# Scale and shift of the second norm moved behind the turn, b2 moved to the residual, first chunk's W1 product split

**Trace summary.** The page is one execution under the profiler, slowest core; times in us unless marked ns, Lnnn a source line. Parts: engine busy times, 40 slices in busy tenths (PEclk is TensorE's granted clock), DMA queues, the critical chain, the costliest instruction groups (busy, mean ns, idle before and its releaser), DMA issues.

```text
span 102.8 us, 2051 instructions
## 1 busy us (share of the span) xinstructions
PE 97.7 (95%) x662; PEld 84.1 (82%) x662; DVE 76.6 (74%) x300; ACT 54.4 (53%) x121; POOL 66.1 (64%) x119
## 2 busy tenths in 40 slices
PE   5999999999999999999988999999999999999990
PEld 5896689696777989896968897989698988888880
DVE  5299978898999887799697949955984489807072
ACT  0612927892565274845954495469527362373600
POOL 2986496838994999588999897889789234000000
PEclk9999999999999999999999999999999999999999
DMA  1578990000000000200200020002001100020202
GB/s 29 153 226 233 258 357 26 6 0 3 0 0 0 0 13 0 102 0 0 102 0 0 6 102 0 0 23 85 0 0 64 38 0 0 10 102 0 102 26 77
DMA packets 4536, 5.51 MB, mean 54 GB/s; under 512 B 871, under 2 KB 2349, under 8 KB 4526
## 3 DMA queue, kind: packets, MB, share of 16 engines
q1 hardware_dynamic: 4108, 5.18, 15.5%
q10 hardware_dynamic: 290, 0.20, 0.8%
q0 software_dynamic: 128, 0.00, 0.1%
HBM read 3.29 MB, written 2.10 MB: 52 GB/s over the span
## 4 chain that ended last, share of the span: by engine, by line
PE 48%; POOL 24%; DVE 14%; issue 5%; ACT 5%; POOLq 0%; DVEq 0%
PE p_y L1024 16%; POOL rstd L287 8%; PE p_h L989 5%; PE p_t L873 5%; PE p_h L993 4%; PE p_h L990 4%; POOL skip_part L310 4%; ACT n L774 3%; POOL w L355 3%; POOL x_shifted L302 2%; PE p_bc L877 2%; DVE w_part L622 2%; DVE w L646 2%; DVE raw_stats L453 2%; POOL var_eps L281 2%
## 5 line engine op out<-in xcount | busy, mean ns | idle before, releaser
L799 ACT ACTIVATE h<-p_h,b_col 128x512 f32<-128x512 f32 x32 | 21.6, 687 | 24.2 <-PE p_h L993 21.3
L1024 PE MATMUL p_y<-w_sb,h 128*128 128x128 f32 x232 | 30.5, 276 | 0.0
L1024 PEld LDWEIGHTS p_y<-w_sb,h 128*128 128x128 f32 x232 | 28.2, 192 | 0.6 <-ACT h L799 0.3
L287 POOL TENSOR_TENSOR rstd<-var_eps,minus_half 128x4 f32<-128x4 f32 x16 | 16.7, 1045 | 0.3
L774 ACT ACTIVATE n<-x_sb,norm_bias,rstd 128x128 f32<-128x128 f32 x32 | 13.2, 487 | 4.4 <-POOL norm_bias L292 4.4
L989 PE MATMUL p_h<-v_hi,w_lo 128*128 128x512 f32 x28 | 12.3, 441 | 0.0
L993 PE MATMUL p_h<-v_lo,w_hi 128*128 128x512 f32 x28 | 11.1, 398 | 0.2 <-DVE v_lo L655 0.2
L990 PE MATMUL p_h<-v_hi,w_hi 128*128 128x512 f32 x28 | 11.0, 394 | 0.0
L596 DVE TENSOR_TENSOR z<-p_bc,shift_state 128x128 f32<-128x128 f32 x15 | 4.3, 286 | 8.2 <-PE p_bc L925 4.2
L355 POOL TENSOR_TENSOR w<-w_part,shift 128x512 f32<-128x512 f32 x5 | 6.4, 1289 | 4.6 <-DVE w_part L622 4.6
L319 POOL TENSOR_TENSOR skip<-skip_part,x_shifted 128x512 f32<-128x512 f32 x6 | 7.9, 1316 | 2.0 <-DVE w L646 1.3
(11 more groups left out here) (223 smaller groups left out, 203.4 us busy)
## 6 DMA issues: line engine op xcount, KB each, us to landing
x_sb<-in_x_dram SPq DMA_DIRECT2D x8, 256.0 KB, 5.0
out_dram<-y SPq DMA_DIRECT2D x7, 256.0 KB, 2.0
w_sb<-in_L_cond_W_dram SPq DMA_DIRECT2D x2, 256.0 KB, 5.2
wmod<-in_L_cond_Wm_dram SPq DMA_DIRECT2D x1, 256.0 KB, 3.4
out_dram<-y SPq DMA_DIRECT2D x4, 64.0 KB, 1.6
wmod<-in_L_cond_Wm_dram ACTq DMA_DIRECT2D x1, 128.0 KB, 2.5
wmod<-in_L_cond_Wc_dram SPq DMA_DIRECT2D x1, 128.0 KB, 3.6
cond_sb<-in_cond_dram ACTq DMA_DIRECT2D x1, 64.0 KB, 1.9
```

The lines of the kernel that those rows point to most:

```text
L287: pool.tensor_tensor(rstd[k][:, c, :], var_eps[k][:, c, :], minus_half[:, :], ALU.pow) \
L799: nc.scalar.activation(h[:, c % 2, f, :], p_h[f % 2][:, :], ACT.Gelu_apprx_tanh, bias=b1_col[:, f:f + 1]).then_inc(h_ready, 1)
L1024: ins = pe.matmul(ff_bank[:, j * D:(j + 1) * D], h[:, c % 2, f, j * NB:(j + 1) * NB], w2_sb[:, f, :], start=False, stop=ends)
```

**Timings so far.**

| what | before |
|---|---|
| time, median of three runs | 104.7 us (104.64 to 105.08) |
| the profiled execution: its own time, its span | 104.53 us, 102.8 us |
| granted TensorE clock | 1.0 over the whole span |
| busy, share of the span: TensorE, VectorE, ScalarE, GpSimd | 95%, 74%, 53%, 64% |
| busy us of VectorE and of GpSimd in 45 to 55 us | 8.85 and 8.96 of 10.00 |
| first W1 product of chunks 1 to 7 starts at (us) | 36.25, 46.02, 56.95, 66.90, 76.92, 86.14, 93.34 |
| chain that ended last, share of the span | TensorE 48%, GpSimd 24%, VectorE 14%, ScalarE 5%, issue 5% |

**Task.**

```python
mod = t @ Wm + bm
shift_a, scale_a, gate_a, shift_ff, scale_ff, gate_ff = split(mod, 6)
u = ln(x) * (1 + scale_a) + shift_a
# diagonal complex recurrence over the 32 steps: state = Lam_bar * state + B_bar u
a = 2 * real(state @ C.T) + D_diag * u
y1 = x + gate_a * a
scale_c, shift_c = split(t @ Wc + bc, 2)
v = (ln(y1) * (1 + scale_c) + shift_c) * (1 + scale_ff) + shift_ff
out = y1 + gate_ff * (gelu_tanh(v @ W1 + b1) @ W2 + b2)
```

**Patch.** For chunks 2 to 6 the normalised tile `n2` is turned as it is; the tables `scale2` and `shift2` are turned once into `scale2T` and `shift2T`, and VectorE scales the turned tile in PSUM and writes the shifted one to `v` in SBUF, from which `v_hi` and `v_lo` are made. `shift_w` of GpSimd is gone. The bias product on TensorE is gone too: `gate_ff * b2` is added to `y1` beforehand, on GpSimd for chunks 1 to 7 and on VectorE for chunk 0. Chunk 0 uses the three split products like the others, with the split of W1 placed earlier on GpSimd. D_diag is loaded as a broadcast to 128 rows instead of being spread by a product. The order of work in the loops of all engines is changed.

```diff
+            def residual_with_bias(c):
+                pool.wait_ge(ff_shift_ready, 1)
+                pool.wait_ge(y1_ready, c + 1)
+                pool.tensor_tensor(steps(y1_ff[:, c, :]), steps(y1[:, c, :]), over_steps(ff_shift), ALU.add) \
+                    .then_inc(residual_ready, 1)
...
-            def shift_w(c):
-                if c >= RING:
-                    pool.wait_ge(w_in_psum, c - RING + 1)
-                pool.wait_ge(w_part_ready, c + 1)
-                pool.tensor_tensor(steps(w[:, c % RING, :]), steps(w_part[:, c % RING, :]), over_steps(shift2), ALU.add) \
-                    .then_inc(w_ready, 1)
...
             pool.wait_ge(w_ready, 1)
+            low_w1()
             skip_tables()
             shift_x(2)
-            low_w1()
             rstd_of(0, 3)
             scale_skip(2)
             rstd_of(1, 1)
             pool.wait_ge(w_ready, 2)
             add_skip(2)
-            rstd_of(0, 4)
             shift_x(3)
             scale_skip(3)
             rstd_of(1, 2)
+            rstd_of(0, 4)
             add_skip(3)
             for i in range(1, NC):
                 if i >= 2 and i + 2 < NC:
                     scale_skip(i + 2)
                     add_skip(i + 2)
-                if i + 1 < NC - 1:
-                    shift_w(i + 1)
                 if i + 3 < NC:
                     shift_x(i + 3)
+                if i + 4 < NC:
+                    rstd_of(0, i + 4)
                 if i + 2 < NC:
                     rstd_of(1, i + 2)
-                if i + 4 < NC:
-                    rstd_of(0, i + 4)
+                residual_with_bias(i)
...
-            def scale_w(c):
-                s = c % RING
-                dve.wait_ge(n2_ready, c - EARLY + 1)
-                if c >= RING:
-                    dve.wait_ge(w_ready, c - RING + 1)
-                dve.tensor_tensor(steps(w_part[:, s, :]), steps(n2[:, s, :]), over_steps(scale2), ALU.mult) \
-                   .then_inc(w_part_ready, 1)
+            def scale_v(c):
+                dve.wait_ge(w_in_psum, c + 1)
+                if c == EARLY:
+                    dve.wait_ge(ff_tablesT_ready, 1)
+                dve.tensor_tensor(steps(p_t2[:, :]), steps(p_t2[:, :]), over_steps(scale2T), ALU.mult) \
+                   .then_inc(v_scaled, 1)
+
+            def shift_v(c):
+                dve.wait_ge(v_scaled, c - EARLY + 1)
+                dve.tensor_tensor(steps(v[:, c % 2, :]), steps(p_t2[:, :]), over_steps(shift2T), ALU.add) \
+                   .then_inc(v_ready, 1)
...
-                dve.tensor_tensor(v_lo[:, s, :], p_t2[:, :], v_hi[:, s, :].bitcast(F32), ALU.subtract) \
+                whole = p_t2[:, :] if c in direct_norm2 else v[:, c % 2, :]
+                dve.tensor_tensor(v_lo[:, s, :], whole, v_hi[:, s, :].bitcast(F32), ALU.subtract) \
                    .then_inc(v_lo_ready, 1)
 
-            def add_ff(c):
+            def gate_ff_output(c):
                 dve.wait_ge(w2_done, c + 1)
                 ff_bank = p_y[c % 2]
                 dve.tensor_tensor(steps(ff_bank[:, :]), steps(ff_bank[:, :]), over_steps(gate_ff), ALU.mult) \
                    .then_inc(gated_ff_ready, 1)
+
+            def add_residual(c):
+                dve.wait_ge(residual_ready, c + 1)
                 dve.wait_ge(gated_ff_ready, c + 1)
-                dve.tensor_tensor(y2[:, c, :], ff_bank[:, :], y1[:, c, :], ALU.add).then_inc(y2_ready, 1)
+                dve.tensor_tensor(y2[:, c, :], p_y[c % 2][:, :], y1_ff[:, c, :], ALU.add).then_inc(y2_ready, 1)
+            def first_residual():
+                dve.wait_ge(b2_landed, 16)
+                dve.wait_ge(skip_parts_ready, 1)
+                dve.tensor_tensor(ff_shift[:, :], gate_ff[:, :], b2_rows[:, :], ALU.mult).then_inc(ff_shift_ready, 1)
+                dve.wait_ge(ff_shift_ready, 1)
+                dve.tensor_tensor(steps(y1_ff[:, 0, :]), steps(y1[:, 0, :]), over_steps(ff_shift), ALU.add) \
+                   .then_inc(residual_ready, 1)
...
             scale_input(0)
             multiply_by_q()
-            raw_stats_of(0, 1, [0, 1])
+            raw_stats_of(0, 1, [0])
             state(0, 0)
-            raw_stats_of(0, 1, [2, 3])
+            raw_stats_of(0, 1, [1, 2, 3])
             state(0, 1)
...
+            low_v(0)
             scale_input(2)
-            split_b2()
             raw_stats_of(0, 3, [3])
             mean1(3)
             gate_state(1)
@@ -723,35 +729,41 @@
             scale_input(3)
             raw_stats_of(0, 4, [2, 3])
             mean1(4)
+            gate_state(2)
             low_v(1)
-            gate_state(2)
             add_state(2)
             raw2(2)
             mean2(2)
-            state(3, 0)
+            first_residual()
             for i in range(1, NC):
+                if i + 4 < NC:
+                    raw1(i + 4)
+                if i + 2 < NC:
+                    state(i + 2, 0)
+                gate_ff_output(i - 1)
+                if i + 2 < NC:
+                    state(i + 2, 1)
+                add_residual(i - 1)
+                if i + 4 < NC:
+                    mean1(i + 4)
                 if i == NC - 2:
                     scale_direct_w(NC - 1)
                     shift_direct_w(NC - 1)
-                add_ff(i - 1)
                 if i == 1:
-                    state(3, 1)
-                if i + 4 < NC:
-                    raw1(i + 4)
+                    gate_state(i + 2)
+                if i + 1 < NC - 1:
+                    scale_v(i + 1)
+                    shift_v(i + 1)
                 if i >= 2 and i + 2 < NC:
-                    state(i + 2, 0)
-                if i >= 2 and i + 2 < NC:
-                    state(i + 2, 1)
-                if i + 1 < NC - 1:
-                    scale_w(i + 1)
-                if i + 4 < NC:
-                    mean1(i + 4)
+                    gate_state(i + 2)
                 if i + 2 < NC:
-                    gate_state(i + 2)
                     add_state(i + 2)
+                if i == NC - 3:
+                    low_v(i + 1)
+                if i + 2 < NC:
                     raw2(i + 2)
                     mean2(i + 2)
-                if i + 1 < NC:
+                if i + 1 < NC and i != NC - 3:
                     low_v(i + 1)
                 if i + 3 < NC:
                     scale_input(i + 3)
@@ -777,7 +789,7 @@
 
             def norm2(c):
...
             def high_v(c):
-                act.wait_ge(w_in_psum, c + 1)
+                if c in direct_norm2:
+                    act.wait_ge(w_in_psum, c + 1)
+                else:
+                    act.wait_ge(v_ready, c - EARLY + 1)
                 if c >= RING:
                     act.wait_ge(w1_done, NF * (c - RING + 1))
-                into = v_first[:, :] if c == 0 else v_hi[:, c % RING, :]
-                nc.scalar.copy(into, p_t2[:, :]).then_inc(v_hi_ready, 1)
+                whole = p_t2[:, :] if c in direct_norm2 else v[:, c % 2, :]
+                nc.scalar.copy(v_hi[:, c % RING, :], whole).then_inc(v_hi_ready, 1)
...
             norm1(2)
-            act.wait_ge(b2_landed, 32)
-            act.wait_ge(ones_r_ready, 1)
-            nc.scalar.copy(b2_split[0:1, :], b2_rows[0:1, :])
-            nc.scalar.copy(b2_hi[32:33, :], b2_rows[32:33, :]).then_inc(b2_hi_ready, 1)
+            act.wait_ge(ff_tablesT_in_psum, 1)
+            nc.scalar.copy(scale2T[:, :], p_h[1][:, 2 * D:3 * D])
+            nc.scalar.copy(shift2T[:, :], p_h[1][:, 3 * D:4 * D]).then_inc(ff_tablesT_ready, 1)
...
-            norm1(4)
             for i in range(1, NC):
                 gelu(0, i)
                 gelu(1, i)
                 if i + 1 < NC - 1:
                     norm2(i + 1)
-                if i >= 2 and i + 3 < NC:
+                if i + 3 < NC:
                     norm1(i + 3)
                 gelu(2, i)
+                if i == NC - 3:
+                    high_v(i + 1)
                 gelu(3, i)
-                if i + 1 < NC:
+                if i + 1 < NC and i != NC - 3:
                     high_v(i + 1)
 
...
             def turn_w(c):
-                pe.wait_ge(w_ready, c + 1)
-                if c >= 1:
+                direct = c in direct_norm2
+                if direct:
+                    pe.wait_ge(w_ready, direct_norm2.index(c) + 1)
+                else:
+                    pe.wait_ge(n2_ready, c - EARLY + 1)
+                if c >= 1 and c - 1 in direct_norm2:
                     pe.wait_ge(v_hi_ready, c)
-                if c >= 2:
-                    pe.wait_ge(v_lo_ready, c - 1)
+                    pe.wait_ge(v_lo_ready, c)
+                elif c >= 1:
+                    pe.wait_ge(v_ready, c - EARLY)
                 for j in range(STEPS):
-                    last = turn(p_t2[:, j * D:(j + 1) * D], w[:, c % RING, j * D:(j + 1) * D], NB)
+                    at = slice(j * D, (j + 1) * D)
+                    src = w[:, direct_norm2.index(c), at] if direct else n2[:, c % RING, at]
```

(166 more changed lines are left out.)

**After the run.** The edit cost 3.7% of the run time.

The changed kernel takes 108.82 us (median of four runs, 108.41 to 109.0) against 104.84 us before (four runs; the 104.7 us above is the median of three of them): a ratio of 1.037, with a 95% interval of 1.033 to 1.041. The profiled execution took 108.78 us, with a span of 107.0 us against 102.8. It is slower by 4.0 us where 3.5 us of gain were forecast, and outside the forecast range.

The account below looks back on a forecast made before the run. TensorE, issuing almost without a gap from about 20 us, was taken as the bound: 104.7 - 3.9 + 1.0 = 101.8 us, less about 0.6 for earlier second norms, gave 101.2 us, range 99.7 to 103.3.

Parts of the forecast that it names:

- waited for by nobody soon: On GpSimd, the residual with bias replaces the 1.29 us shift, is as long, and no engine needs its result soon.
- the two PSUM passes: On VectorE between turn and split: two passes of about 0.69 us in place of one, at the gate pass's 695 ns pace.
- The waits for GpSimd's shift at 54 and 74 us: TensorE's waits for the shifted second norm, 0.61 us at 54.32 and a similar one at 74.04, should end: about 1.2 us.
- the forecast's way to a slower kernel: VectorE becomes the bound, v_lo about 0.9 us late in each of chunks 2 to 6, 4.5 us in all: 105.3 us; slower 0.07.
- The bias products (0.23 us per chunk): On TensorE, seven bias products of 0.23 us go, saving 1.6 us.
- The 0.6 us that were added for earlier second norms: GpSimd's queue, freed of a wait per chunk, should give about 0.6 us more by earlier second norms.
- The wait before the turn at 74 us: TensorE's gap before the turn at 74.04, through GpSimd's 1.31 us shift, taken as similar to the 0.61 us at 54.32.
- The four small bias products of the last chunk: On TensorE in the last chunk, four small bias products go, saving about 0.2 us.

**Why the prediction was wrong.**

**The step that failed** was the claim that GpSimd's residual with bias, as long as the shift that it replaces (1.29 us before, 1.28 after), is "waited for by nobody soon". In chunks 1 to 5 TensorE shows no wait that goes back to it. At the end it decided the time. The residuals of chunks 5, 6 and 7 stand in GpSimd's queue behind the last reciprocal root, so they run in a row from 87.4 to 91.2 us, just when VectorE makes the direct second norm of chunk 7, for which TensorE waits next.

**The main cause of the slowdown is that these three residuals hold up VectorE**, first by a semaphore (0.99 us) and then by blocking. The four operations of the first half of chunk 7's norm took 2.54 us beside them instead of 1.13. TensorE stood still for 3.63 us, and its granted clock then averaged 0.57 for 4 us, about 1.0 us more. With the three residuals in GpSimd's 4.3 us of idle time ahead of the root, and the norm put back ahead of chunk 5's residual on VectorE, the kernel took 104.11 us instead of 108.82: 4.7 us of the 7.6 us between forecast and result. Moving only the residuals of chunks 5 and 6 gave 105.89 us; moving only the norm gave 107.91, because it then met all three residuals and its second half took 4.10 us. With both of these moves, and the residual of chunk 7 left beside the norm, the kernel took 104.95 us. So 0.9 us of the loss (105.89 against 104.95) goes with the norm's later place in VectorE's order.

With the norm alone put back ahead, its second half shows the blocking one operation at a time: operations of about 0.29 us (1.14 us for four with nothing beside them) took 1.29, 1.36 and 1.34 us, each about as long as the residual (1.27, 1.32, 1.31 us) that had begun 0.11 to 0.13 us before it. With all three residuals moved, the statistics of chunk 7, with one input in SBUF, took 0.86 us beside a residual, no more than elsewhere. The Trainium skill, "SBUF — State Buffer", sections "Who interferes with whom" and "Summary: rules for kernel authors", says that a VectorE instruction with two inputs in SBUF contends with a GpSimd instruction that reads SBUF, and that the one that comes second stands still until the first is done. The trace agrees in these three operations.

**What the trace of before already showed.** GpSimd's load was taken as harmless once nobody waits for its result. But before the change, the scale of the second norm, two SBUF inputs, took 1032 ns on the mean and 1.53 us at 71.01 us, where a GpSimd addition of 1.27 us had begun at 70.72 us, while the gate pass of the same shape in PSUM took 695 ns. That row was the warning. The operation at 71 us, then its group, both before the change:

```profile
71.01 1.53 DVE L622 TENSOR_TENSOR w_part<-n,scale 128x512 f32<-128x512 f32 x1
...
L622 DVE TENSOR_TENSOR w_part<-n,scale 128x512 f32<-128x512 f32 x5 | 5.2, 1032 | 0.7 <-ACT n L784 0.7
```

**Right: the two PSUM passes.** Scaling and shifting behind the turn were priced at 0.69 us each and took 0.70 and 0.69. The waits for GpSimd's shift at 54 and 74 us are gone, and chunk 2 lasts 9.79 us instead of 10.93. VectorE did not become the bound, which was the forecast's way to a slower kernel: with all its passes kept, the kernel still came to 104.11 us. So the slowdown came by a way that the forecast had not priced.

**Wrong in size: the gain before the tail.** Even without the tail's loss the kernel takes 104.11 us and not 101.2. Two terms were too large, and a third is not seen.

- The bias products (0.23 us per chunk) were counted as saved. In the chunks from 2 on, the third part of W2 now follows the W1 products directly and waits for the GELU, so chunks 2 to 4 last 9.77 to 9.79 us, where chunk 3 lasted 9.70 before. With the turn of a later chunk's first norm, 0.44 us, moved into that gap in chunks 2 to 4, and only one residual left beside chunk 7's norm, they last 9.46 to 9.58 us, and the kernel takes 104.34 us against 104.95 without that move.
- Chunk 1 was counted as a bias product shorter and lasts 11.07 us instead of 9.77. By the trace TensorE waits 0.53 us there for a state on VectorE, which stands behind the first residual and the statistics of chunk 5, and 0.59 us for a GELU, which stands on ScalarE behind a first norm whose root GpSimd now makes later. No run changed this chunk, so these two waits are read and not tested. TensorE in the changed kernel:

```profile
39.82 0.49 PE L930 MATMUL p_bc<-z,carry 128*128 128x128 f32 x2 [0.53 <-DVE z L589]
...
44.47 1.16 PE L1034 MATMUL p_y<-w_sb,h 128*128 128x128 f32 x8 [0.59 <-ACT h L814]
```

- The 0.6 us that were added for earlier second norms, from a freer GpSimd queue, are shown by no run.

Two smaller readings of the trace before were off. The wait before the turn at 74 us was put beside the 0.61 us at 54 us; by the starts of the products around them the gaps are about 0.3 and 0.8 us. The four small bias products of the last chunk, put at 0.2 us, took 0.4 us (94.57 to 94.97 us). Together they change the sum by about 0.1 us.

The move of the last W2 part of chunk 5 into chunk 6 is not to blame: put back alone, it gave 108.32 us, with the same 2.54 us for half of chunk 7's norm.

**What to carry to other kernels.**

Work that is moved to an engine because nobody waits for it must also be placed by what it runs beside: list the long GpSimd operations and the VectorE operations with two SBUF inputs on the critical path, and let them not overlap. Look at the last chunk by itself, where queues that were balanced in the loop run on with work left over. And count a removed TensorE instruction as a gain only where TensorE has its next operands at that moment; otherwise it was filling a wait.

**What the runs showed of the hardware.**

- VectorE did not slip its short operations in between GpSimd's: with three residuals queued in a row (3.82 us), VectorE finished one operation of 0.29 us in each, and the fourth after the last. Four such operations took 1.14 us beside none, 2.07 beside one and 4.10 beside three, while the residuals kept 1.27 to 1.32 us.
- TensorE's granted clock was 1.0 up to a wait of 3.63 us and then showed its lower level, 0.50 of full speed, from 94 to 96 us, before returning to 1.0. In other runs, a wait of 2.37 us at the same place was followed by 0.50 from 93 to 96 us, and one of 1.39 us left it at 1.0.
